# First tile split block by block, the seam's loads and first max units moved beside the last tiles, one add a group moved to VectorE

**Profiler page.** The page is one execution under the profiler, slowest core; times in us unless marked ns, Lnnn a source line. Parts: engine busy times, 40 slices in busy tenths (PEclk is TensorE's granted clock), DMA queues, the critical chain, the costliest instruction groups (busy, mean ns, idle before and its releaser), DMA issues. The chain is left out here.

```text
span 3251.8 us, 62349 instructions
## 1 busy us (share of the span) xinstructions
PE 3136.3 (96%) x21128; PEld 1966.1 (60%) x21128; DVE 2111.3 (65%) x3643; ACT 1748.8 (54%) x2163; POOL 2619.3 (81%) x1166
## 2 busy tenths in 40 slices
PE   4999969999999999999999999999999999999989
PEld 3888845555555555555555555555555555555567
DVE  6444435777777777776777777767777777766544
ACT  2333315764676467645764676457646764444421
POOL 0222228999999999999999999999999999999930
PEclk9999979999999999999999999999999999999999
DMA  5888881121212121212121212121212121312146
GB/s 222 226 226 226 234 201 28 34 52 45 59 34 52 45 59 34 52 45 61 34 52 45 59 34 52 45 61 33 53 45 59 34 52 45 109 33 63 38 162 230
DMA packets 269597, 266.10 MB, mean 82 GB/s; under 512 B 179920, under 2 KB 190288, under 8 KB 267728
## 3 DMA queue, kind: packets, MB, share of 16 engines
q1 hardware_dynamic: 269264, 261.91, 29.4%
HBM read 153.09 MB, written 108.53 MB: 80 GB/s over the span
## 5 line engine op out<-in xcount | busy, mean ns | idle before, releaser
L882 POOL TENSOR_TENSOR acc_p<-acc_p,pT 128x1024 f32<-128x1024 f32 x864 | 2063.4, 2388 | 83.8 <-ACT pT L784 2.4
L1016 DVE CUSTOM_DVE_ANT_0 junk<-ps,bias 128x1024 bf16<-128x1024 f32 x1152 | 1409.5, 1224 | 740.7 <-PE ps L594 726.7
L784 ACT ACTIVATE pT<-ps 128x1024 f32<-128x1024 f32 x1152 | 1125.4, 1029 | 839.6 <-PE ps L639 820.9
L658 PE MATMUL ps<-pT,v_sb 128*64 128x512 f32 x4608 | 1115.8, 605 | 0.0
L639 PE MATMUL ps<-q_rows,rows 63*128 63x256 f32 x4608 | 917.2, 279 | 0.0
L628 PE MATMUL ps<-q_hi,k_st 64*128 64x512 f32 x2304 | 908.6, 394 | 8.2 <-DMA q_rows<-neg_max 7.6
L630 PE MATMUL ps<-q_hi,k_st 64*128 64x512 f32 x2304 | 911.9, 396 | 0.0
L632 PE MATMUL ps<-q_rows,k_st 64*128 64x512 f32 x2304 | 897.9, 390 | 0.0
L639 PEld LDWEIGHTS ps<-q_rows,rows 63*128 63x128 f32 x4608 | 863.8, 187 | 14.7
L594 PEld LDWEIGHTS ps<-k_max,q_hi 64*128 64x128 f32 x2304 | 299.5, 185 | 479.7 <-DVE maxes L1016 394.0
L594 PE MATMUL ps<-k_max,q_hi 64*128 64x512 f32 x2304 | 538.3, 448 | 40.8 <-DMA k_max<-k_scratch 19.0
(11 more groups left out here) (67 smaller groups left out, 2096.2 us busy)
## 6 DMA issues: line engine op xcount, KB each, us to landing
q_scratch<-qk_stage SPq DMA_DIRECT2D x96, 256.0 KB, 4.0
k_scratch<-qk_stage SPq DMA_DIRECT2D x96, 256.0 KB, 4.2
q_hi<-q_scratch SPq DMA_DIRECT2D x192, 128.0 KB, 2.8
k_st<-k_scratch SPq DMA_DIRECT2D x48, 512.0 KB, 3.9
rows_scratch<-pieces SPq DMA_DIRECT2D x80, 224.0 KB, 4.1
rows<-rows_scratch SPq DMA_DIRECT2D x40, 448.0 KB, 4.9
x_sb<-in_xT SPq DMA_DIRECT2D x8, 1536.0 KB, 10.6
v_scratch<-v_stage SPq DMA_DIRECT2D x48, 256.0 KB, 4.0
```

The source lines that it names most:

```text
L658: mm = nc.tensor.matmul(ps_o[half * D:(half + 1) * D, :], v_sb[:, j, :], pT[:, pair_buffer(at, s), half, :], start=(s == 0), stop=(s == NP ...
L784: nc.scalar.activation(pT[:, pair_buffer(gg, s)], ps[:, bank:bank + 2, :], ACT.Exp).then_inc(exp_done, 1)
L882: nc.gpsimd.tensor_tensor(dst[:], src, pT[:, pair_buffer(gg, s)], ALU.add).then_inc(pool_added, 1)
L1016: nc.vector.tensor_tensor_reduce(out=junk[:, c, :], in0=banks.rearrange("p a n -> p (a n)"), in1=bias[:, (odd + gl // HG) % 2, cb - c + NC ...
```

**Starting point.**

- time, median of three: 3251.94 us (3251.72 to 3252.86)
- time of the profiled execution: 3253.56 us
- its span: 3251.8 us
- TensorE matmul busy: 3136.3 us (96%)
- GpSimd busy: 2619.3 us (81%)
- VectorE busy: 2111.3 us (65%)
- ScalarE busy: 1748.8 us (54%)
- GpSimd adds, line 882, acc_p into acc_p: 864, 2388 ns each
- 400 to 440 us: granted clock, DMA share: 1.00, 0.79
- 440 to 480 us: granted clock, TensorE busy: 0.63, 15.33 us
- 480 to 520 us: granted clock, TensorE busy: 0.77, 27.95 us
- 1500 to 2000 us: TensorE busy, GpSimd busy: 499.40 us, 484.08 us

**Computes.**

```python
g = x.reshape(2, 64, 48, 32, 16)
xn = ((g - mean(g, (1, 2, 4))) / sqrt(var(g, (1, 2, 4)) + 1e-5)).reshape(2, 3072, 512)
q, k, v = split_heads(xn @ w_qkv)            # 8 heads, 64 channels each
attn = softmax(q @ k.T * 64 ** -0.5 + row_tab[rel_row] + col_tab[rel_col])
out = x + merge_heads(attn @ v) @ w_out
```

**Change tried.**

- Start: the four x blocks of batch 0 are loaded first, then the four weight blocks (each into a place of its own), then batch 1. The first tile is normalised and split block by block, GpSimd splits off the low parts of weight blocks 0 and 1, VectorE those of 2 and 3, and TensorE waits for each block at its first use. The statistics of batch 1 are spread over tiles 1 to 5.
- Seam: the loads of the first groups, the bias tables of head 0, the split of w_out and the 14 first max units are issued in the last three tiles (load_early, early_unit); buffers are laid out so that they lie where x or the weights are no longer needed. The first group's fourth and fifth row tables are loaded in group 0. v_scratch is stored with a token tile's index inside the partition, so that a load of v reads runs of 2 KB.
- Each group: ScalarE copies one half of the group's first pair to PSUM, VectorE adds the other (add_first), GpSimd adds the other 11 pairs in 10 adds, and VectorE adds the first pair's sum to the copied half (raise_acc) before it adds the halves. The key sums come one batch later.
- End: x of the second output step is loaded after the last group.

```diff
-COPY_BATCH, HALF_BATCH, SUM_BATCH, INV_BATCH = 2, 3, 3, 4
+FIRST_BATCH = 1
+COPY_BATCH, HALF_BATCH, SUM_BATCH, INV_BATCH = 2, 3, 4, 5
 INV_PARTS = 2
 OUT_BANK, SUM_BANK, MAX_BANK = 6, 7, 4
-ADDS = NP - 1
+ADDS = NP - 2
...
+LAST_UNITS = (1, 1, 1, 1, 1, 1, 1, 1, 2, 2, 2, 0)
+AVG_TILE, AVG_BLOCKS, AVG_AT = NTT - 1, (0, 2), 4
+def last_units(m):
+    return range(sum(LAST_UNITS[:m]), sum(LAST_UNITS[:m + 1]))
...
-            sp.dma_start(w_raw, w_qkv[0:128, :]).then_inc(w_loaded, 16)
             sp.dma_start(avg, avg_in).then_inc(consts_loaded, 16)
-            for b in range(B):
-                for c in range(CT):
-                    sp.dma_start(x_sb[:, b * CT + c, :], xT[b, c * 128:(c + 1) * 128, :]).then_inc(
-                        x_loaded[b * CT + c], 16)
-                    if b == 0 and c > 0:
-                        sp.wait_ge(w_hi_done, c)
-                        sp.wait_ge(w_lo_done, c)
-                        sp.dma_start(w_raw, w_qkv[c * 128:(c + 1) * 128, :]).then_inc(w_loaded, 16)
+            for i in range(CT):
+                sp.dma_start(x_sb[:, i, :], xT[0, i * 128:(i + 1) * 128, :]).then_inc(x_loaded[i], 16)
+            for c in range(CT):
+                sp.dma_start(w_raw[c], w_qkv[c * 128:(c + 1) * 128, :]).then_inc(w_loaded[c], 16)
+            for i in range(CT):
+                sp.dma_start(x_sb[:, CT + i, :], xT[1, i * 128:(i + 1) * 128, :]).then_inc(x_loaded[CT + i], 16)
...
+            def load_early(n, m):
+                if (n, m) == (LAST - 2, 0):
+                    sp.wait_ge(x_lo_done, CT * NTT)
+                    batch_stored(sp, 0)
+                    load_bias_tables(0)
+                if n == LAST - 2 and 1 <= m <= 2:
+                    load_q_hi(0, m - 1)
+                if (n, m) == (LAST - 2, 3):
+                    load_k_max(0, 0)
+                if (n, m) == (LAST - 2, 4):
+                    load_q_lo(0, 0)
+                if (n, m) == (LAST - 1, 0):
+                    sp.wait_ge(x_lo_done, CT * B * NTT)
+                    sp.dma_start(wo_raw[:], w_out.rearrange("(c p) n -> p c n", p=128)).then_inc(wo_raw_in, 16)
+                if (n, m) == (LAST - 1, 1):
+                    for par in range(2):
+                        sp.dma_start(hots_in[D:128, par, :], onehots).then_inc(onehots_loaded, 16)
+                if (n, m) == (LAST - 1, 8):
+                    sp.wait_ge(wo_lo_done, 1)
+                    sp.dma_start(wo_dram[0], wo_top[:].bitcast(F32)).then_inc(wo_stored, 16)
+                    sp.dma_start(wo_dram[1], wo_rest[:].bitcast(F32)).then_inc(wo_stored, 16)
+                if (n, m) == (LAST, 0):
+                    sp.wait_ge(wo_stored, 32)
+                    for par in range(2):
+                        sp.wait_ge(rows_stored[par], 16 * ROW_PAIRS * ROW_PARTS // 2)
+                if n == LAST and m < NCB:
+                    load_k(0, 0, BLOCKS[0][m])
+                    load_rows(0, ROW_ORDER.index(BLOCKS[0][m] + NCB - 1))
+                if n == LAST and NCB <= m < 2 * NCB:
+                    load_v(0, 0, BLOCKS[0][m - NCB])
+                if n == LAST and m in (6, 7, 9, 11):
+                    if m == 6:
+                        sp.wait_ge(onehots_set, 1)
+                    set_max_row(0, 0, (6, 7, 9, 11).index(m))
...
                     steps = [(w, x, c) for c in range(CT)
                              for w, x in ((w_hi, x_hi), (w_hi, x_lo), (w_lo, x_hi))]
+                    units = last_units(m) if n == LAST else ()
                     for k, (w, x, c) in enumerate(steps):
+                        if k % 6 == 0 and k // 6 < len(units):
+                            early_unit(units[k // 6])
+                        if (n, m) == (0, 0) and k % 3 == 0:
+                            pe.wait_ge(w_hi_done, c + 1)
+                            pe.wait_ge(w_lo_done[c], 1)
+                            pe.wait_ge(x_lo_done, c + 1)
...
+            def early_unit(w):
+                if w == 0:
+                    pe.wait_ge(lo_done, 8 * (LAST - 1) + MAX_BANK + 2)
+                wait(pe, unit_maxed, w)
+                max_unit(0, w // NU, w % NU, ps_max)
...
-            for w in range(LEAD):
-                wait(pe, unit_maxed, w - 2)
-                max_unit(0, w // NU, w % NU, ps[:, 2 * (w % 3):2 * (w % 3) + 2, :])
+            for k in range(2):
+                average(0, k, proj_bank(0, 0))
+            pe.wait_ge(stats_step, 3)
+            over_tiles(project)
+            pe.wait_ge(lo_done, 8 * B * NTT)
+            pe.wait_ge(v_done, 4 * B * NTT)
+            pe.wait_ge(ones_set, 1)
...
+            for c in range(2):
+                split_w(c)
             root(0)
-            split_x(0, 0, 0, 0)
-            over_tiles(evacuate, lambda: root(1))
-            projection_over(act)
-            act.wait_ge(onehots_loaded, 32)
-            nc.scalar.activation(q_rows[D:128], hots_in[D:128], ACT.Copy).then_inc(onehots_set, 1)
+            split_w(2)
+            for c in range(CT):
+                if c == 2:
+                    split_w(3)
+                act.wait_ge(x_normed, c + 1)
+                nc.scalar.activation(x_hi[:, 0, c, :], x_sb[:, c, 0:TT], ACT.Copy).then_inc(x_hi_done, 1)
+            over_tiles(evacuate)
...
+            def copy_first(h, gg):
+                G = HG * h + gg
+                act.wait_ge(exp_done, NP * G + 1)
+                wait(act, o_normed, 2 * (G - 1))
+                nc.scalar.activation(ps[:, SUM_BANK, :], pT[:, pair_buffer(gg, 0), 1, :], ACT.Copy).then_inc(first_copied, 1)
...
+                if not final:
+                    act.wait_ge(first_added, G + 2)
                 nc.scalar.activation(ps[:, SUM_BANK, :], acc[:, 1, :], ACT.Copy).then_inc(acc_copied, 1)
...
+                src = acc_p[:] if s > 2 else pT[:, pair_buffer(gg, 1)]
...
+                    if n == LAST:
+                        for w in last_units(m):
+                            max_unit(0, 0, w // NU, w % NU, ps_max, early=True)
...
+            def add_first(h, gg):
+                G = HG * h + gg
+                dve.wait_ge(first_copied, G + 1)
+                nc.vector.tensor_tensor(acc_f[:, gg % 2, :], ps[:, SUM_BANK, :], pT[:, pair_buffer(gg, 0), 0, :], ALU.add
+                                        ).then_inc(first_added, 1)
+            def raise_acc(h, gg):
+                G = HG * h + gg
+                dve.wait_ge(acc_copied, G + 1)
+                dve.wait_ge(first_added, G + 1)
+                nc.vector.tensor_tensor(ps[:, SUM_BANK, :], ps[:, SUM_BANK, :], acc_f[:, gg % 2, :], ALU.add
+                                        ).then_inc(acc_raised, 1)
...
+            def low_x(c):
+                dve.wait_ge(x_hi_done, c + 1)
+                V.tensor_tensor(x_lo[:, 0, c, :], x_sb[:, c, 0:TT], x_hi[:, 0, c, :].bitcast(F32), ALU.subtract
+                                ).then_inc(x_lo_done, 1)
+            for c in range(2):
+                low_x(c)
+            for c in range(2, CT):
+                norm(c, 0)
+            for c in range(2, CT):
+                low_w(c)
+                low_x(c)
+            over_tiles(low_qk)
...
+                                invert(h, gg - 2, 1)
+                            if (k, i) == (0, 1) and not (first and gg < 2):
                                 normalise(h, gg - 2)
                             if (k, i) == (1, 0) and not (first and gg == 0):
                                 join_o(h, gg - 1)
+                            if (k, i) == (FIRST_BATCH, 1):
+                                add_first(h, gg)
                             if (k, i) == (HALF_BATCH, 0) and not (first and gg == 0):
+                                raise_acc(h, gg - 1)
+                            if (k, i) == (HALF_BATCH, 1) and not (first and gg == 0):
                                 add_halves(h, gg - 1)
-                            if k >= INV_BATCH and i == 0 and not (first and gg == 0):
-                                invert(h, gg - 1, k - INV_BATCH)
+                            if (k, i) == (INV_BATCH, 0) and not (first and gg == 0):
+                                invert(h, gg - 1, 0)
```

More of the change, by code:

```diff
@@ L78, with proj_bank, bank_before @@
 BIAS_AT, BIAS_PER = (1, 0), 2
-COPY_BATCH, HALF_BATCH, SUM_BATCH, INV_BATCH = 2, 3, 3, 4
+FIRST_BATCH = 1
+COPY_BATCH, HALF_BATCH, SUM_BATCH, INV_BATCH = 2, 3, 4, 5
 INV_PARTS = 2
 OUT_BANK, SUM_BANK, MAX_BANK = 6, 7, 4
-ADDS = NP - 1
+ADDS = NP - 2
+LAST = B * NTT - 1
+def proj_bank(n, m):
+    return (6, 7, 0, 1, 2, 3)[m % 6] if n == LAST else (n * NM + m) % 8
+def bank_before(n, m):
+    while True:
+        n, m, bank = (n, m - 1, proj_bank(n, m)) if m else (n - 1, NM - 1, proj_bank(n, m))
+        k = n * NM + m
+        while k >= 0 and proj_bank(*divmod(k, NM)) != bank:
+            k -= 1
+        return divmod(k, NM) if k >= 0 else None
+LAST_UNITS = (1, 1, 1, 1, 1, 1, 1, 1, 2, 2, 2, 0)
+AVG_TILE, AVG_BLOCKS, AVG_AT = NTT - 1, (0, 2), 4
+def last_units(m):
```

(158 more changed lines are left out.)

131 lines of the change are left out of this document (50 added, 81 removed).

**Effect.** New time over old: 0.9836, so faster.

The changed kernel takes 3199.76 us (median of four runs, 3195.22 to 3202.79) against 3251.83 us in the runs beside it: a ratio of 0.9836, 95% interval 0.9821 to 0.985. That is 52 us less. The profiled execution has a span of 3201.0 us against 3251.8 us.

The account below looks back on a forecast made before the run. The prediction took TensorE to bound the kernel almost everywhere. Its terms, 14 + 37 + 2 - 3 + 4 + 1 = 55 us, led from 3251.9 to about 3197 us, with 3184 to 3213 us 8 times in 10.

Parts of the forecast that it names:

- The start: Before the first projection matmul: with x loaded first, statistics end near 24 us, first tile's blocks near 35; saves about 14 us.
- The seam: From the last projection matmul to the first score, 46.4 us before: early loads and max units save 37 us.
- A unit inside the projection: Last tile: each of the 14 max units left beside it takes about 0.35 us of TensorE, 5 us together.
- The traffic: Seam: early loads and projected weights' stores on DMA engines already 80% busy, charged as 3 us of stalls.
- The low clock behind the first score: Seam: some 2 us more saved from TensorE running at its low clock.
- The wait for the last max row: Seam: some 4 us until the last max row has landed behind the last value stores.
- Attention: Groups: TensorE's 4.42 us cadence unchanged, GpSimd not the bound; 4 us back of the 9.8 us wait for halved sums.
- VectorE's margin: Attention batches: VectorE's second unit ends 0.12 us ahead of the next fill; added operations fit, cadence expected unchanged.
- The slower outcome: Attention: added VectorE and ScalarE steps overrun 0.12 us in 576 batches, costing 69 us, about 3266 us; chance of slower 0.03.
- The end: After the last group: one more VectorE step meets a shorter GpSimd queue, 1 us gained of the 4.3 us wait.

**Why the prediction's total held, with two of its terms 13 to 16 us off.**

**The outcome.** The kernel goes from 3251.8 to 3199.8 us; 3197 us was forecast, with 3184 to 3213 us as the range. The cause has two parts. 33 us come from what stands ahead of the first score: TensorE reaches the last tile 12.4 us earlier, and from there the first score 20.5 us earlier, because the loads, the bias builds and the 14 first max units stand beside the last tile and no longer behind it. These two savings are read from the traces; no run put the start or the seam alone back. The other 18 us come from the one add that GpSimd has less in each group: with eleven adds GpSimd needs 27.1 us a group, and 27.75 us in the last head, where TensorE needs 26.93, so GpSimd was the bound. That is shown by two runs: with stage two alone put back as before, the kernel took 3223.8 us, and from the first score to the end 2759.5 us, as before the change (2759.9 us), against 2742.0 us; with eleven adds and only the later places of the sums kept, it took 2759.6 us. That the forecast total was near is luck in part: it hid a seam that saved 15.5 us less than forecast and a stage two and three that saved 13 us more, and the two nearly cancel.

**The start: right.** The forecast was the last statistics near 24 us, the tile's blocks complete near 35, and 14 us saved. The last statistics end at 23.3, the last block's first matmul stands at 39.5, and the last tile starts 12.4 us earlier. The last block came 4 us later than said, but TensorE had done the first nine of the tile's 144 matmuls by then.

**The seam: direction right, size wrong.** The step that failed is the seam's term: 5 us for 14 units, 4 us until the last max row lands, 3 us of stalls for DMA traffic, and 2 us won back from the low clock. From the start of the last tile to the first score that makes 32.7 + 5 + 4 + 3 = 45 us; it took 58.7 us.
- A unit inside the projection costs 0.65 us, not 0.35: with a unit in it, an undisturbed block takes 3.38 us, without one 2.72. Fourteen units are 9.1 us, 4 us more than charged.
- The traffic costs 6 to 7.5 us, not 3. DMA engines at a busy share of 0.79 before go to 0.89 (400 to 420 us) and to about 1 (420 to 440 us), the 256 KB stores land after 7 to 10 us instead of 3, and ScalarE waits up to 4.7 us for a stage buffer. With the w_out stores and the k, row and v loads moved behind the tile, the stores land after 3.2 to 3.5 us and the tile took 48.9 us instead of 55.0; with three of GpSimd's bias builds put earlier in both kernels, 48.3 instead of 55.8. Moving the traffic gained nothing in all (3207.9 and 3204.9 us, one run each), as the first score then waited 14 to 15 us for the row tables.
- 6.5 us stay above the floor of 32.7 + 9.1 = 41.8 us even then, nearly 6 of them in the tile's first two blocks, which take 7.9 and 4.7 us: a wait of 2.7 us at the second unit, and a mean granted clock of 0.73. ScalarE and VectorE are late with the tile before, whose row pieces and w_out split lie on the same two engines. Three bias builds put earlier bought 0.6 us, but the next build still held up VectorE's last row piece (3.34 us in place of 0.69), and with it the first maximum. What a tile without that collision would take was not tried.
- The low clock behind the first score shrank in some profiles only. From first score to first product it is 9.3 us before and 9.8 us in the changed kernel's profile, at a mean granted clock of 0.68 and 0.53, but 7.6 to 7.9 us in the four other profiles with the loads beside the tile. In the last tile it came as well. After the gap that ends at 408.0, projection matmuls start 0.43 us apart, the lower level (1.2 GHz), until 413.6, and then 0.23 us apart again, the upper one (2.4 GHz); the granted clock is 0.50 once more from 437.6 to 444.4 us, beside two waits of 1.6 and 2.7 us that the late stores cause.
- The wait for the last max row behind the tile was right: 3.7 us against 4.

**Attention: the premise was wrong.** It was said that TensorE waits for nobody and GpSimd "wasn't the bound", so only 4 us, part of one 9.8 us wait, could come back. By busy time that looks right: eleven adds of 2.39 us are 26.3 us, less than the 26.93 us of a group. But the adds start 2.46 us apart in heads 1 to 6, which makes 27.09 us for eleven, and 2.53 us apart in the first and last head, 27.8 us. GpSimd falls behind in every group, and once the lag has used up the slack, the other engines are held to GpSimd's pace: the groups away from the loop's edges take 27.07 us on average instead of 26.93, and eight of the last head's 27.75 us each, which are 6.6 of these groups' 12.5 us. The last group takes 28.6 us instead of 19.8, as ScalarE waits for pT and TensorE for the sums. TensorE did wait before the change, 0.49 us once in each of nine groups of the last head, for VectorE's maxima, which stood behind ScalarE's copy and GpSimd's sum. The larger row for it stood at ScalarE: 150.6 us in 76 waits for GpSimd's finished sum. Moving only the deadline of the key sums by a batch, with eleven adds, gave nothing (2759.6 us from the first score to the end).

**VectorE's margin: right.** The slower outcome, in which the added steps overrun the 0.12 us that VectorE was ahead of TensorE's next max unit, did not come. The undisturbed batches keep 4.42 us, and the groups got shorter with 104 us more of VectorE work.

**The end: larger than said.** 1 us was forecast; stage three is 3.0 us shorter, as the last key sums come 12.3 us after its first matmul and no longer 15.5. The 4.3 us wait that the forecast named did not change.

**What to carry to other kernels.**

When a side engine is busy for nearly the whole of a stage, as GpSimd here for 484 of 500 us, compare the distance between the starts of its instructions, not their length, with the stage's period, and look for its queue in the waits of all engines and not in the bound engine's alone. Taking one item off it can be worth more than the bound engine's listed waits. When loads are moved beside a stage whose stores already keep the DMA engines 80% busy, price them by what the stores' landing times will do to the stage buffers; here the loads cost 6 to 7.5 us beside the tile and 14 to 15 us of waiting behind it. Work put into a tile is to be checked at its first unit too: all engines that feed it must have finished the tile before.

**What the runs showed of the hardware that was not expected.**

**The loop's edge.** Stage two runs heads 1 to 6 in a loop of three passes. At its two jumps back TensorE and VectorE stop. Timeline after, at the first jump:

```profile
1430.60 0.08 DVE L1123 DVE_READ_ACCUMULATOR2_ANT maxes<- 128x1 f32 x1
...
1432.79 0.49 PE L656 MATMUL ps<-k_max,q_hi 64*128 64x512 f32 x2 [1.62 <-issue]
...
1435.86 1.23 DVE L1123 CUSTOM_DVE_ANT_0 junk<-ps,bias 128x1024 bf16<-128x1024 f32 x1 [5.17 <-issue]
```

VectorE waits 5.17 us for nothing that the profile shows. The two groups of queries at these jumps cost 3.8 and 3.0 us over 26.93 before, and 5.8 and 7.5 us after; where the loop is left, nothing is lost. With the changed stage two they took 30.7 to 34.5 us in five profiles, without the added steps 29.6 to 30.9 us in three. The granted clock goes with their length. It is 1.00 from 502 to 3092 us before, and 0.90 over each of these two groups after. Over the eight profiles, the five such groups at 1.00 take 29.6 to 30.7 us, and two of these five have the added steps (30.7 us each); the seven at 0.94 or 0.95 take 30.5 to 32.4 us, and the four at 0.89 or 0.90 take 32.5 to 34.5 us. So the lower clock behind the stop goes further than the added steps to tell why they are longer; why the clock falls behind some stops and not behind others stays open. The Trainium skill, "Runtime: NRT & Kernel Launch", section "Instruction fetch mechanics", says that a taken branch whose target lies outside the prefetched pages stalls the engine until the page is fetched; the place of the stall agrees with this.

**GpSimd and VectorE in each other's way.** GpSimd's row piece usually takes 0.95 us. Beside VectorE's split of w_out it takes three times as long, and VectorE's last piece, usually 0.69 us, takes 3.11 us beside the bias build:

```profile
397.33 2.28 DVE L1101 TENSOR_TENSOR wo_rest<-wo_raw,wo_top 128x2048 fp32r<-128x2048 f32 x1
397.49 2.92 POOL L951 TENSOR_TENSOR piece_sum<-pair_t 128x448 f32<-128x448 f32 x1 [1.41 <-DVE pieces L1107]
...
402.81 10.65 POOL L963 TENSOR_TENSOR bias<-row_t,col_t 128x1920 bf16<-128x1920 f32 x3
...
403.64 3.11 DVE L1107 SCALAR_TENSOR_TENSOR pieces<-pieces,neg_lo_t,piece_sum 128x448 fp32r<-128x448 f32 x1 [1.30 <-ACT pieces L808]
```

The Trainium skill, "SBUF — State Buffer", section "SBUF: two separate sides", calls the port pair that the two share an exclusive lock, held for a whole instruction, also by a VectorE instruction with two inputs in SBUF against a GpSimd instruction that reads SBUF. These rows agree with it.

**Spread.** The changed kernel's four executions lie within 7.6 us, three sets of before within 1.6, 3.7 and 6.2 us. In the profiles of the changed kernel and of the run with only stage two put back, whose code up to there is the same, the last tile starts at 400.3 and at 405.5 us.
